# Residual folded into PSUM by an identity product, two VectorE additions given to GpSimd, and new orders of work

**Trace summary.** One profiled execution on the slowest core, in us unless ns is written; L12 is line 12 of the kernel. 1 busy time (PEld: TensorE's weight loads), 2 busy tenths in 40 slices (PEclk: granted clock), 3 DMA queues, 4 the chain that ended last, 5 costly groups with the idle time before them and its releaser, 6 DMA issues.

```text
span 156.3 us, 2964 instructions; the slowest of 8 cores (155.4 to 156.3 us)
## 1 busy us (share of the span) xinstructions
PE 143.9 (92%) x1062; PEld 106.5 (68%) x1062; DVE 96.8 (62%) x212; ACT 96.6 (62%) x295; POOL 51.9 (33%) x53
## 2 busy tenths in 40 slices
PE   7997899999999999999999998869989798999890
PEld 2454687488888878788868756436645465699790
DVE  0011757247843533341619779999899999988952
ACT  3062999958999934948920686251341826899660
POOL 2000462702537200000006906099989826000000
PEclk9999999999999999999999999999999999999999
DMA  3899930005870000000000000000000000001102
GB/s 127 214 272 311 338 130 0 0 4 156 160 271 0 0 4 2 0 0 5 0 0 0 0 0 4 0 0 0 0 0 2 4 2 0 2 4 34 34 0 67
DMA packets 4726, 8.40 MB, mean 54 GB/s; under 512 B 1316, under 2 KB 3300, under 8 KB 4584
## 3 DMA queue, kind: packets, MB, share of 16 engines
q1 hardware_dynamic: 4168, 7.69, 16.2%
q10 hardware_dynamic: 544, 0.52, 1.3%
HBM read 7.69 MB, written 0.52 MB: 53 GB/s over the span
## 4 chain that ended last, share of the span: by engine, by line
PE 72%; ACT 10%; DVE 9%; issue 6%; POOL 1%; POOLq 1%; DVEq 0%; ACTq 0%
PE psum L445 23%; PE psum L563 9%; PE psum L455 6%; PE psum L524 5%; PE psum L470 4%; PE psum L477 4%; PE psum L510 3%; PE psum L646 3%; PE psum L536 3%; DVE st L1104 2%; PE psum L450 2%; PE psum L655 2%; ACT L724 2%; PE psum L594 1%; PE psum L582 1%
## 5 line engine op out<-in xcount | busy, mean ns | idle before, releaser
L1165 POOL TENSOR_TENSOR probs<-probs,rsum 128x512 f32<-128x512 f32 x16 | 16.5, 1041 | 34.3 <-DVE rsum L976 34.3
L757 ACT ACTIVATE probs<-psum,neg_max 128x128 f32<-128x128 f32 x64 | 22.8, 434 | 2.1 <-DVE neg_max L971 2.1
L1194 POOL TENSOR_TENSOR rs<-st,rr 128x512 f32<-128x512 f32 x16 | 20.0, 1274 | 8.7 <-DVE st L1104 8.2
L1175 POOL TENSOR_TENSOR xm<-tmp,xs 128x512 f32<-128x512 f32 x10 | 11.9, 1210 | 31.6 <-DVE tmp L1085 31.1
L1104 DVE TENSOR_TENSOR_SCAN st<-decay,psum 128x512 f32<-128x512 f32 x16 | 18.9, 1206 | 0.0
L757 ACT ACTIVATION_READ_ACCUMULATOR probs<-psum,neg_max 128x1 f32 x64 | 17.0, 274 | 0.0
L445 PE MATMUL psum<-xm,w_sb 128*128 128x256 f32 x64 | 16.0, 392 | 0.0
L455 PE MATMUL psum<-ones_bf 128*128 128x512 bf16 x42 | 12.9, 450 | 3.2 <-issue 1.3
L563 PE MATMUL psum<-hid,w_sb 128*128 128x256 f32 x64 | 15.3, 384 | 0.0
L445 PE MATMUL psum<-y,w_sb 128*128 128x256 f32 x64 | 15.1, 381 | 0.0
L445 PEld LDWEIGHTS psum<-xm,w_sb 128*128 128x128 f32 x64 | 11.5, 189 | 4.4 <-issue 1.9
(11 more groups left out here) (136 smaller groups left out, 263.7 us busy)
## 6 DMA issues: line engine op xcount, KB each, us to landing
w_sb<-W SPq DMA_DIRECT2D x1, 1504.0 KB, 9.7
w_sb<-W SPq DMA_DIRECT2D x1, 1280.0 KB, 10.1
h_sb<-hT SPq DMA_DIRECT2D x2, 512.0 KB, 7.4
w_sb<-W SPq DMA_DIRECT2D x1, 1024.0 KB, 12.4
w_sb<-W SPq DMA_DIRECT2D x1, 768.0 KB, 13.5
w_sb<-W ACTq DMA_DIRECT2D x2, 256.0 KB, 6.3
maa_sb<-MAA SPq DMA_DIRECT2D x1, 512.0 KB, 3.4
out<-x SPq DMA_DIRECT2D x4, 128.0 KB, 2.1
```

Source lines behind the costliest of these rows:

```text
L757: last = fn(probs[:, u % PROBS, n, :], bank(g, f"s{u}")[:, n * P:(n + 1) * P], ACT.Exp, bias=neg_max[:, u % PROBS, n:n + 1], accum_out=sum ...
L1165: tt(probs[:, u % PROBS, :, :], probs[:, u % PROBS, :, :], rsum[:, u % PROBS, :].unsqueeze(2).broadcast_to([P, 4, KEYS]), ALU.mult).then_i ...
L1175: tt(xm[:, k % XM, :, :].rearrange("p h (b s) -> p (h b) s", b=GB), tmp[:, k % TMP, :, :].rearrange("p h (b s) -> p (h b) s", b=GB), xs[0] ...
L1194: tt(rs[:, (RH * g + n) % RS, :], st[:, n % STATES, :], flat(rr[g]), ALU.mult).then_inc(rs_made.sem, 1)
```

**Old kernel.**

| what | value |
|---|---|
| median of 3 runs | 179.59 us |
| all three runs | 179.89, 158.4, 179.59 us |
| profiled execution, its own time | 158.15 us |
| profiled execution, span of the slowest core | 156.3 us |
| spans of the eight cores | 155.4 to 156.3 us |
| granted TensorE clock of the cores | 0.996 to 1.000 |
| PE, PEld busy | 143.9 us (92%), 106.5 us (68%) |
| DVE, ACT, POOL busy | 96.8 us (62%), 96.6 us (62%), 51.9 us (33%) |
| chain that ended last | PE 72%, ACT 10%, DVE 9%, issue 6% |

**Task.**

```python
def _block(x, state, ...):                       # x: output of the attention layer, (64, 64, 256)
    xa = _ln(x, ln1_w, ln1_b)
    ...                                          # token shift, five mixed inputs, r, k, v, w, g
    def step(s, rkvw):                           # s: 8x8 per head, 32 heads
        r_t, k_t, v_t, w_t = rkvw
        a = k_t[..., :, None] * v_t[..., None, :]
        out = jnp.einsum('bhi,bhij->bhj', r_t, u * a + s)
        s = a + w_t[..., :, None] * s
        return (s, out)
    ...
    og = ((og - m) / jnp.sqrt(va + 1e-05)).reshape(b, l, e) * gn_w + gn_b
    x1 = x + og * g @ Wo.T
    xc = _ln(x1, ln2_w, ln2_b)
    sx2 = jnp.concatenate([state[:, 0:1] - xc[:, :1], xc[:, :-1] - xc[:, 1:]], axis=1)
    xk2 = xc + sx2 * ffn_maa_k
    xr2 = xc + sx2 * ffn_maa_r
    rr = jax.nn.sigmoid(xr2 @ Wfr.T)
    kk = jnp.square(jax.nn.relu(xk2 @ Wfk.T))
    return x1 + rr * (kk @ Wfv.T)
```

**Change tried.**

- `res1`, `res2`: the addition of `x1` to the output product, on VectorE before, becomes a third product per half of channels into the same bank (identity matrix times `x1`) and a plain copy from PSUM to SBUF on ScalarE.
- `ob1`, `ob2`: the addition of the gated bias to `og` moves from VectorE to GpSimd, as a piece of its own.
- `fin1`, `fin2`: the multiply stays on VectorE; the last addition moves to GpSimd.
- All five orders, the banks and the fillers are new; the number of fillers stays 42. The loads come in a new order.

The two tables of banks are left out of the diff (marked "...").

```diff
@@ -100,40 +100,41 @@
 
 
 BANKS = {
...
 }
-PE_ORDER = """0:q 0:k0 0:k1 0:sc0 0:v1 0:sc1 0:v0 0:tr1 1:q 0:tr2 0:tr0 0:bias 0:tr3 0:bias3 1:k0 1:k1 0:tr4 0:va0 0:tr6 0:tr5 0:tr7 1:sc0 0:va1 1:v0 0:o 0:bias2
-1:tr0 1:sc1 0:rms 1:tr1 1:v1 0:w0 1:tr2 0:w1 1:tr3 0:w3 1:tr4 1:va0 1:tr5 1:tr6 1:tr7 0:w2 1:va1 0:c0 1:o 0:c1 0:c2 1:rms 0:c3 0:sel 1:w0 0:mean0 1:w1
-1:w2 0:var0 1:c0 1:w3 1:c1 0:maa 1:c2 0:xp 1:c3 0:x4 0:V 1:mean0 0:td1 0:K 1:var0 0:vb0 0:td2 0:R 0:vb1 0:G 0:coef 1:maa 1:xp 1:x4 1:V 1:td1 1:K 1:vb0
-1:td2 0:ga0 1:R 1:vb1 0:ga1 1:G 0:cen2 0:cen1 0:gvar2 1:coef 0:gvar1 1:ga0 0:C2 0:C1 0:O1 0:O2 1:ga1 0:var1 0:var2 1:cen1 1:cen2 1:gvar1 1:gvar2 0:fk1
-0:fr1 0:fk2 0:fv1 1:C1 0:fr2 0:fv2 1:var1 1:C2 1:O2 1:O1 1:var2 1:fr1 1:fk1 1:fk2 1:fv1 1:fr2 1:fv2"""
-ACT_ORDER = """0:qt 0:kt0 0:kt1 0:ex0 0:ex1 0:ex2 0:vv1 0:ex3 0:vv0 0:pt1 0:ex5 0:ex4 0:ex6 0:ex7 0:pt3 1:qt 1:kt1 1:kt0 0:pt5 0:pt7 0:ev0 0:row0 0:ev1 1:ex0 1:ex1
-1:ex2 0:ysq 1:ex3 0:lna 1:ex5 1:ex4 1:pt1 1:vv1 1:ex6 1:vv0 1:pt3 1:ex7 0:ge0 1:pt5 1:ev0 1:pt7 0:ge1 1:ev1 0:ge2 1:ysq 0:ge3 1:lna 1:ge0 0:sq0 0:sel
-1:ge1 0:row1 0:lnr0 0:sh0 1:ge2 1:ge3 0:th 0:V 0:tw 1:sq0 1:lnr0 0:K 0:f0 0:f1 0:f2 0:e1 0:decay 0:R 0:f3 0:f4 0:f5 1:sh0 1:row0 0:G 1:th 0:f6 0:f7
-0:gw 1:V 1:tw 1:K 1:f0 1:f1 1:f2 1:e1 1:decay 1:R 1:f3 1:f4 1:f5 1:f6 1:f7 0:gsq2 1:G 0:lng2 0:gsq1 0:lng1 0:sq2 0:sq1 1:gw 0:lnr1 0:lnr2 1:gsq1
-1:gsq2 1:lng1 1:lng2 0:relu1 0:sg1 1:row1 0:relu2 1:sq1 0:sg2 1:lnr1 1:sq2 1:lnr2 1:sg1 1:relu1 1:relu2 1:sg2"""
-DVE_ORDER = """0:mask 0:mx0 0:mx1 0:mx2 0:mx3 0:in0 0:in1 0:mx4 0:mx5 0:mx6 0:in2 0:in3 0:mx7 0:pt2 0:fold0 0:in4 0:fold5 0:in5 0:in6 0:in7 0:pt0 0:pt4 0:pt6 0:at0
-1:mx0 1:mx1 0:at1 1:mx2 1:mx3 1:in0 1:in1 0:y 0:fold3 1:pt0 0:ysum 1:in2 1:mx4 1:mx5 0:yn 1:mx6 1:in3 1:in4 1:pt2 1:mx7 1:in5 1:in6 1:in7 1:pt4 1:pt6
-0:fold1 0:fold2 1:at0 1:at1 1:y 1:ysum 1:yn 0:x1 0:hm0 0:ct0 0:hv0 0:nm0 0:sx0 0:z 0:fold4 0:tm0 0:tm1 1:x1 0:tm2 1:hm0 0:tm3 1:ct0 0:tm4 1:hv0 1:nm0
-0:kv0 0:kv1 0:kv2 0:st0 0:kv3 0:st2 0:kv4 0:st3 1:sx0 0:gate 1:z 0:st1 0:st4 0:bonus 0:kv5 0:kv6 1:tm0 1:tm1 0:kv7 1:tm2 0:st7 0:st5 1:tm4 1:tm3 0:st6
-1:kv0 1:kv1 1:kv2 1:st1 1:st0 1:st2 1:kv3 0:sum1 1:kv4 0:sum2 1:st3 1:kv5 1:st4 0:gn2 1:st5 1:kv6 0:gn1 1:kv7 0:og2 0:og1 1:st6 1:st7 0:ct2 0:ct1
-1:gate 0:hv1 1:bonus 0:res1 0:hv2 1:sum1 1:sum2 0:nm1 0:sx1 0:xk1 0:nm2 0:xr1 0:sx2 0:xk2 1:gn1 0:xr2 1:og1 1:gn2 0:fin1 1:ct1 1:og2 1:hv1 0:res2
-0:fin2 1:ct2 1:nm1 1:hv2 1:sx1 1:xr1 1:xk1 1:nm2 1:sx2 1:xk2 1:res1 1:xr2 1:res2 1:fin1 1:fin2"""
+PE_ORDER = """0:q 0:k0 0:k1 0:sc0 0:v1 0:v0 0:tr0 0:sc1 0:tr1 1:k0 1:k1 0:tr2 0:tr3 1:q 0:bias3 0:tr4 0:tr5 0:va0 0:tr6 0:bias 0:tr7 1:sc0 0:va1 1:v0 0:o 0:bias2
+1:tr0 1:sc1 1:tr1 0:rms 1:v1 1:tr2 0:w1 0:w3 1:tr3 0:w0 1:va0 1:tr6 1:tr4 1:tr5 1:tr7 0:w2 1:va1 0:c0 1:o 0:c1 0:c2 1:rms 0:c3 0:sel 1:w0 0:mean0 1:w1
+1:w2 0:var0 1:w3 1:c0 1:c1 0:maa 1:c2 0:xp 1:c3 0:x4 0:V 1:mean0 0:td1 0:K 1:var0 0:vb0 0:td2 0:R 0:G 0:coef 0:vb1 1:maa 1:xp 1:V 1:td1 1:x4 1:K 1:vb0
+1:td2 0:ga0 1:R 1:vb1 0:ga1 1:G 0:cen1 0:cen2 1:coef 0:gvar2 0:gvar1 1:ga0 0:C2 0:C1 0:O2 0:O1 1:ga1 0:var1 1:cen1 1:cen2 0:var2 1:gvar1 1:gvar2 0:fk1
+0:fr1 0:fk2 0:fv1 1:C1 0:fr2 0:fv2 1:var1 1:C2 1:O1 1:var2 1:O2 1:fr1 1:fk1 1:fk2 1:fr2 1:fv1 1:fv2"""
+ACT_ORDER = """0:qt 0:row0 0:kt0 0:kt1 0:ex0 0:vv1 0:ex1 0:ex2 0:vv0 0:ex3 0:pt1 0:ex4 0:ex5 0:pt3 0:ex6 0:ex7 1:kt1 1:qt 1:kt0 0:pt5 0:pt7 0:ev0 0:ev1 1:ex0 1:ex1
+1:vv0 1:ex2 0:ysq 1:ex3 0:lna 1:ex4 1:ex5 1:vv1 1:pt1 1:ex6 1:pt3 1:ex7 0:ge0 1:pt7 1:pt5 1:ev0 1:ev1 0:ge1 0:ge2 1:ysq 0:row1 0:ge3 1:lna 1:ge0 0:sq0
+0:sel 1:ge1 0:lnr0 0:sh0 1:ge2 0:th 1:ge3 0:V 1:sq0 0:tw 1:lnr0 0:K 0:f0 0:f1 0:f2 0:f3 0:e1 0:decay 0:R 1:sh0 1:row0 0:G 0:f4 1:th 0:f5 0:f6 0:f7
+0:gw 1:V 1:tw 1:K 1:f0 1:f1 1:f2 1:f3 1:e1 1:decay 1:R 1:f4 1:f5 0:gsq1 1:f6 0:gsq2 1:G 0:lng2 1:f7 0:lng1 0:sq1 1:gw 0:sq2 0:lnr1 0:res1 1:gsq1
+1:gsq2 0:lnr2 1:lng1 1:lng2 0:relu1 0:sg1 1:row1 0:relu2 0:res2 1:sq1 0:sg2 1:lnr1 1:sq2 1:lnr2 1:sg1 1:relu1 1:relu2 1:res1 1:res2 1:sg2"""
+DVE_ORDER = """0:mask 0:mx0 0:mx1 0:in0 0:mx2 0:in1 0:pt0 0:mx3 0:mx4 0:mx5 0:in2 0:mx6 0:mx7 0:in3 0:in4 0:pt2 0:in5 0:in6 0:fold5 0:in7 0:pt6 0:pt4 0:fold0 0:at0
+1:mx0 1:mx1 0:at1 1:mx2 1:mx3 1:in0 1:in1 0:y 1:pt0 0:ysum 0:fold3 1:in2 1:mx4 1:mx5 1:mx6 0:yn 1:in3 1:pt2 1:mx7 0:fold1 1:in4 1:in5 1:in6 1:in7
+1:pt6 1:pt4 1:at0 1:at1 1:y 1:ysum 1:yn 0:fold2 0:x1 0:hm0 0:ct0 0:hv0 0:fold4 0:nm0 0:sx0 0:z 0:tm0 0:tm1 1:x1 0:tm2 1:hm0 0:tm3 1:ct0 0:tm4 1:hv0
+1:nm0 0:kv0 0:kv1 0:kv2 0:kv3 0:st0 1:sx0 0:st2 0:gate 1:z 0:st3 0:st1 0:bonus 0:kv4 0:kv5 0:kv6 0:kv7 1:tm0 1:tm1 0:st4 1:tm2 1:tm3 0:st7 0:st5 1:tm4
+0:st6 1:kv0 1:kv1 1:kv2 1:st0 1:kv3 1:st1 1:st2 0:sum1 0:sum2 1:kv4 1:st3 0:gn1 1:st4 1:kv5 0:gn2 1:st5 0:og2 0:og1 1:kv6 1:kv7 1:st6 1:st7 0:ct1
+1:gate 1:bonus 0:hv1 0:ct2 1:sum1 1:sum2 0:hv2 0:nm1 0:sx1 0:xk1 0:nm2 0:xr1 0:sx2 0:xk2 1:gn1 1:og1 1:gn2 0:xr2 0:fin1 1:og2 1:ct1 1:hv1 0:fin2 1:ct2
+1:nm1 1:hv2 1:sx1 1:xr1 1:xk1 1:nm2 1:sx2 1:xk2 1:xr2 1:fin1 1:fin2"""
 POOL_ORDER = """0:pn0 0:pn1 0:pn2 0:pn3 0:pn4 0:pn5 0:pn6 0:pn7 1:pn0 1:pn1 1:pn2 1:pn3 1:pn4 1:pn5 1:pn6 1:pn7 0:xm0 0:xm1 0:xm2 0:xm3 0:xm4 0:rk 0:rs0 0:rs1 0:rs2
-0:rs3 1:xm0 1:xm1 1:xm2 0:rs4 0:rs5 1:xm3 1:xm4 0:rs6 0:rs7 1:rk 1:rs0 1:rs1 1:rs2 1:rs3 1:rs4 1:rs5 1:rs6 1:rs7"""
-SP_ORDER = """0:h 0:mask 0:loadx 0:loadv 0:s0 0:loado 0:loadc 1:s0 1:h 0:row0 0:loadw 0:loadf 1:row0 0:loadm 0:loadr 0:row1 1:row1 0:store1 0:store2 1:store1
+0:rs3 1:xm0 1:xm1 1:xm2 1:xm3 0:rs4 0:rs5 1:xm4 0:rs6 0:rs7 1:rs0 1:rk 1:rs1 1:rs2 1:rs3 1:rs4 0:ob2 0:ob1 1:rs5 1:rs6 1:rs7 1:ob1 0:fin1 1:ob2 0:fin2
+1:fin1 1:fin2"""
+SP_ORDER = """0:h 0:loadc 0:mask 0:loadx 0:row0 0:loadw 0:loadv 1:h 0:row1 0:loadf 0:loado 1:row0 0:loadr 0:loadm 0:s0 1:s0 1:row1 0:store1 0:store2 1:store1
 1:store2"""
-WARM = {(0, "q"): 17, (0, "k0"): 1, (0, "bias3"): 6, (1, "maa"): 7, (1, "xp"): 3, (1, "x4"): 4, (1, "coef"): 3, (0, "C2"): 1}
+WARM = {(0, "q"): 17, (0, "k0"): 1, (0, "sc0"): 6, (0, "v1"): 1, (1, "sc0"): 1, (0, "vb1"): 1, (1, "xp"): 3, (1, "V"): 9, (0, "C2"): 3}
 LENT = {}
 
 
@@ -685,7 +686,12 @@
                 elif piece in ("O1", "O2"):
                     i = int(piece[-1])
                     wait(pe, og_made[i], g, 1)
-                    project(opened(g, piece), "Wo", [og[:, k, COLS[i]] for k in range(HALVES)], width=TH).then_inc(filled_by(g, piece), 1)
+                    to = opened(g, piece)
+                    for m in range(HALVES):
+                        for k in range(HALVES):
+                            mm(to[:, m * TH:(m + 1) * TH], w("Wo", k, m * P, m * P + P), og[:, k, COLS[i]], start=(k == 0), stop=False)
+                        last = mm(to[:, m * TH:(m + 1) * TH], mat("ident"), x1[:, g, m, COLS[i]], start=False, stop=True)
+                    last.then_inc(filled_by(g, piece), 1)
                 elif piece in ("fk1", "fk2", "fr1", "fr2"):
                     i = int(piece[-1])
                     n = ("fk", "fr").index(piece[0:2])
@@ -881,6 +887,10 @@
                         fn(gate_b[:, :, h, :], by_batch(gate[:, h, :]), ACT.Copy, scale=v("gn_b", h))
                         last = fn(gate[:, h, :], gate[:, h, :], ACT.Copy, scale=v("gn_w", h))
                     last.then_inc(gated[0].sem, 1)
+                elif piece in ("res1", "res2"):
+                    i = int(piece[-1])
+                    ready(sc, g, f"O{i}")
+                    fn(x2[:, g, :, COLS[i]], bank_rows(g, f"O{i}"), ACT.Copy).then_inc(freed_by(g, f"O{i}"), 1)
                 elif piece in ("relu1", "relu2"):
                     i = int(piece[-1])
                     ready(sc, g - 1, f"fv{i}")
@@ -1126,24 +1136,12 @@
                     taken(ve, g, f"cen{i}")
                     wait(ve, grstd_made[i], g, 1)
                     tt(rows_of(og, i), rows_of(gate, i), rows_of(og, i), ALU.mult).then_inc(og_scaled[i].sem, 1)
-
-                    wait(ve, og_scaled[i], g, 1)
-                    tt(rows_of(og, i).rearrange("p h (b s) -> p h b s", s=S), rows_of(og, i).rearrange("p h (b s) -> p h b s", s=S),
-                       gate_b[:, BATCHES[i], :, :].rearrange("p b h s -> p h b s"), ALU.add).then_inc(og_made[i].sem, 1)
-                elif piece in ("res1", "res2"):
-                    i = int(piece[-1])
-                    ready(ve, g, f"O{i}")
-                    tt(x2[:, g, :, COLS[i]], bank_rows(g, f"O{i}"), x1[:, g, :, COLS[i]], ALU.add).then_inc(freed_by(g, f"O{i}"), 1)
                 elif piece in ("fin1", "fin2"):
                     i = int(piece[-1])
                     wait(ve, fin_made[i], g, 0)
                     taken(ve, g, f"fr{i}")
                     ready(ve, g, f"fv{i}")
                     stt(rows_of(ft, i), rows_of(tr, i), 1.0, bank_rows(g, f"fv{i}"), ALU.add, ALU.mult).then_inc(freed_by(g, f"fv{i}"), 1)
-
-                    taken(ve, g, f"O{i}")
-                    taken(ve, g, f"fv{i}")
-                    tt(x2[:, g, :, COLS[i]], x2[:, g, :, COLS[i]], rows_of(ft, i), ALU.add).then_inc(fin_made[i].sem, 1)
 
```

(10 more changed lines are left out.)

**After the run.** Slower: a run takes 2.3% more time than it did.

The changed kernel takes 162.03 us (161.61 to 162.49, four runs) against 158.4 us and 158.45 us of the kernel before: a ratio of 1.0226, 95% interval 1.0206 to 1.0246, slower by 2.3%. The forecast was 157.4 us with a range up to 159.8 us.

What follows compares the result with a forecast made beforehand. The prediction saw no single engine bounding the last third, with TensorE, VectorE and ScalarE all nearly full. Near zero there plus 0.5 to 1 us gained at the start took 158.4 us to 157.4 us, range 154.6 to 159.8 us.

Steps and rivals of the forecast that it cites:

- TensorE's work in the recurrence as unchanged: Middle of the kernel: a TensorE queue with the same work as before, so no change of time there.
- a stall in new banks or fillers: Only an extra beyond the worst case: needed for slower by over 2%, which was given a chance of 0.09.
- 0.5 to 1 us of gain here: Start: new orders of loads and first pieces may bring 0.5 to 1 us, since TensorE idles there.
- Near zero: Last third: VectorE's 1.0 to 1.5 us gain against 1.0 us on TensorE and 0.35 us at the end.
- the relief of VectorE: Last third: about 3 us of a full VectorE queue goes, bringing perhaps 1.0 to 1.5 us.
- the 1.0 us that the forecast had TensorE take back: Group 1's stretch: half of the identity products' 2.0 us falls where TensorE has 0.84 us free.
- the last products for the gather 0.4 us forward: Recurrence: two additions leave VectorE, so the gather's last products come about 0.4 us earlier.
- An identity product: TensorE: eight added, two instances each, 16 x 0.123 = 2.0 us in all.
- ScalarE copies: Four added, about 0.37 us each; two ahead of group 1's group norm and layer norm, 0.7 us.
- a GpSimd addition: Eight added, estimated at 0.65 us each, half of the 1275 ns of a 512 wide one.
- Its worst way: No start gain; TensorE's 1.0 us, ScalarE's 0.7 us and the slower last addition in series: 160.3 us, slower by 1.3%.

**Why the prediction was wrong.**

The main cause of the 2.3% is two side effects of the new lists, one after the other on the slowest cores. The first is a gap of 1.99 us on TensorE in the recurrence, near 104 us. It costs every core 0.7 us by itself, and on most cores TensorE's clock then drops to half (granted clock 0.50, that is 1.2 of 2.4 GHz), which costs such a core 1.3 to 1.7 us more. The second is a load of 320 KB, put second in its queue, which holds up the query weights: the first product of the slowest core starts 1.7 us late. With that load issued fifth and two VectorE products moved ahead of two others, nothing else changed, the largest span fell from 159.3 to 159.6 us down to 156.0 us (156.8 us in the kernel before), and the time to 158.76 and 159.29 us against 158.48 us for the kernel before. On the slowest core the parts add up to its 3.3 us of longer span: +1.7 for the late start, -0.9 between the first product and the recurrence, +2.2 in the recurrence, +0.3 in the tail.

1. *The clock and the gap.* The forecast took TensorE's work in the recurrence as unchanged and named a stall in new banks or fillers only as an extra for the worst case. This step failed. The new order has four `kv` products on VectorE directly ahead of group 1's first mixing product, where the old one had two; TensorE's next bank comes free only behind them. The old order has 1.31 us idle there, the new one 1.99 us, and its nine fillers wait behind the gap for the same bank, so they can't fill it. On 5 of 8 cores of the profiled execution they then ran in 2.76 to 3.59 us instead of 2.10 us. Moving seven fillers to an earlier place left 2.3 us idle, in two gaps of 1.65 and 0.64 us, a fall on three of eight cores, and the time at 162.43 us. Shortening the gap to 1.08 us took the fall away on every core, and took the recurrence from 41.7 us at full clock back to 40.9 us (41.0 us before). That run was made on another chip than the others. The Trainium skill, "TensorE: Matmul & The Clock Gate" (section "What's actually happening"), says that the clock gate watches the engine's activity in a window that runs on its own, not reset by the start of a kernel; by that rule the same code may be hit on one core and not on another. The trace agrees: all eight cores have the same gap and five have the fall; with the old list of loads, one of eight.

2. *The start.* The forecast had 0.5 to 1 us of gain here, with no row behind it, and its 157.4 us takes the whole 1 us. The size was near, which is luck for a term without a row: from the first query product to the recurrence it takes 84.5 us before, 83.6 us on the slowest core of the changed kernel, and 83.4 to 83.5 us on every core with both side effects taken away. But the forecast had no term for a loss at the start. The query weights come by another queue; 320 KB of small matrices were now issued 0.45 us behind the first activations, and the weights landed 6.3 to 8.4 us after issue instead of 5.2 to 6.4 us. The first query product started at up to 8.9 us instead of 7.2 us. With that one load moved back to fifth place it started by 7.6 us on all cores, and the largest span fell to 158.2 us, 1.1 to 1.4 us less. A kernel on eight cores is as late as its latest core, and the first product's start differs by core (6.0 to 8.9 us).

3. *The sum of the tail.* "Near zero" measured +0.3 us from the end of the gather to the last addition (21.2 to 21.5 us), but for another reason than the forecast gave. The forecast credited 1.0 to 1.5 us for the relief of VectorE. It was busy 1.8 us less between 133 and 148 us and gave back nothing that shows: with the operations moved into the old lists, otherwise as before, the kernel took 160.75 us against 158.55 us, 2.2 us more. This step failed too. VectorE was full there, but it was not what the end waited for. The variance product of the last layer norm waited its turn on TensorE behind two residual outputs, and these had grown by their identity products: ScalarE's longest wait for it rose from 1.2 to 2.0 us. With the residual alone moved the spans rose by 1.2 to 1.3 us, near the 1.0 us that the forecast had TensorE take back. The new orders have the variance product ahead of one of the two outputs; that is likely part of how they take the tail from 22.8 back to 21.5 us: in the old lists, with all operations moved, this swap alone brought 0.35 to 0.6 us.

4. *The recurrence.* The forecast had the last products for the gather 0.4 us forward, as two additions leave VectorE. The scans did end 0.2 us earlier, but the same additions, now on GpSimd, stand ahead of the products that the gather needs, and it ended 0.6 us later (with the operations moved into the old lists). Of the 2.2 us of the moves, 0.9 to 1.1 us is GpSimd's: this queue, and a last addition of 0.73 us instead of 0.43 us. In the changed kernel this queue costs nothing: one of the three products runs ahead of the last scans, and the last one ends 1.5 us behind the last scan, as before.

5. *Terms that held.* An identity product (two instances) 0.22 us, near the forecast's 0.25; ScalarE copies 0.37 us, as forecast; a GpSimd addition 0.73 us where half of the wide one had given 0.65. The Trainium skill, "GPSIMD Engine Reference" (section 4.1, "Engine selection"), puts two-input elementwise work there at about twice VectorE's time; the trace has 0.73 to 0.43 us at 256 elements, 1.7 times.

6. *The forecast's own bounds.* Its worst way adds 1.0, 0.7 and 0.35 us to 158.4 us, which makes 160.45 us and not 160.3 us, and either lies outside its range, which ends at 159.8 us.

What stays open: the device time lies 2.3 to 2.9 us above the slowest core's span in the changed kernel, and 1.8 us in the kernel before. This difference of 0.5 to 1.1 us is part of the loss. It is also there, and larger (2.8 and 3.3 us), in the kernel with both side effects taken away, and is not there when the operations alone are moved (1.8 us). No view shows it. Nor was a kernel run that has the new orders without the moves, so what the moves cost inside the new orders is not measured by itself.

**What to carry to other kernels.**

Relieving the fullest engine pays only where the chain waits for it; look at what queues ahead of the product that the last stage needs, and what work is added to that queue. When a list of one engine is reordered, find the longest idle gap that it makes on TensorE and look at the granted clock behind it, on all cores: a filler that waits for the same bank as the work behind it fills nothing. And a load early in one queue can delay the weights of another; read the start of every core, not of one.

**What the runs showed of the hardware.**

With a gap of 1.99 us, and 0.47 us idle shortly before it, TensorE's clock dropped to half on 5 of 8 cores of the profiled execution; with gaps of 1.65 and 0.64 us on 3 of 8; with one of 1.31 us (0.57 us before it, the kernel before) and one of 1.08 us (0.47 us before it) on none of 8. The mean clock of a core agrees over all executions: 0.989 or less in 21 of 32 core executions of the changed kernel, in none of 24 with the gap of 1.08 us.
